# Attention scores of a small transformer layer: two heads per slot of 64 partitions each, maxima and exponentials in units of two banks

## The edit

Two heads share one slot of `qs` and one of `ks`, 64 partitions each; the zero fill is gone. Each score product contracts the 64 partitions of its head, and the two heads of a slot write two different banks. The ring of scores has two slots of two banks. A maximum, an exponential and a causal select each cover both banks. The rows of the maxima are written by two DMAs of SyncE's queue, where one of GpSimd's did it. The stack step fills two slots for each of queries and keys.

```diff
-PT_SLOTS = 10
+SLOTS = NH // 2
+PT_SLOTS = 5
+def rows_of(e):
+    return slice(ROWS * e, ROWS * (e + 1))
 def max_units(qt, hh):
     w = max(1, 512 // (P * (qt + 1)))
-    return [("max", qt, h, w) for h in range(HH * hh, HH * hh + HH, w)]
+    return [("max", qt, s, w) for s in range(PAIRS * hh, PAIRS * (hh + 1), w)]
 def exp_units(p, g):
-    for kt in range(2 * p + 2):
-        w = 4 if kt == 2 * p + 1 else 2
-        units += [("exp", p, g, kt, j, w) for j in range(0, 4, w)]
+    return [("exp", p, g, kt) for kt in range(2 * p + 2)]
-    "q": [("stack", i) for i in range(HH)],
+    "q": [("stack", i) for i in range(PAIRS)],
 WEAVE = """
-qqqhqchqmq qllmqmmhmc hhmcmmmhmc lmsmcmcmAm cAmAmsmmAa mAmAmmlmma haaAAmmham aAAaAammaa
-mAaaaamsaa aalmaammmB amlmmBaBBm bBamBmlmaB mmBmabbaBm amBasBBbBB balabbBBBb bBaBBbBbBb
-BbbBBbBbBB bbbbbbbbbb fbbfbfbfbf ffbffbffbf bbffbfffff ffffffffff fffffff
+qqhchqmqll mhmchhcmmh mclsmccmAm cAmsmAamAm lmahaaAmha aAAaamaamA aaaamsaaaa
+laammBalma BmbBamlaBm BmabbaamBa sBbBbalabb BBbbaBbBbB bbbBbBbBbb bbbbbbbbfb
+bfbfbfbfff bffbffbfbb ffbfffffff ffffffffff fffff
 """
-        bank = [... f"bank{i}", [P, 512], F32 ... for i in range(8)]
+        double = [... f"double{i}", [P, 2, 512], F32 ... for i in range(2)]
+        bank = [... f"bank{i}", [P, 512], F32 ... for i in range(4, 8)]
-        qs, ks = sb("qs", [P, NH, S], F32R), sb("ks", [P, HH, S], F32R)
+        qs, ks = sb("qs", [P, SLOTS, S], F32R), sb("ks", [P, SLOTS, S], F32R)
-        scores, general, weighted = ring("scores", (0, 1, 2, 3)), ring("general", (4, 5)), ring("weighted", (6, 7))
+        scores, general, weighted = ring("scores", double), ring("general", bank[0:2]), ring("weighted", bank[2:4])
+        mids = ring("mids", (double[0][:, 0, :], double[0][:, 1, :]))
...
         # TensorE, stack
-                        ins = T.matmul(ps[:, :], pick[:, which, a, :], parts[:, part, tile, :], start=(part == 0), stop=(part == 1))
+                        for u in range(2):
+                            ins = T.matmul(ps[:, u, :], pick[rows_of(u), which, b, :], parts[rows_of(u), part, tile, :], start=(part == 0), stop=(part == 1))
         # TensorE, maxima
-                T.matmul(ps[:, 0:w * n]..., identb[:, :], maskq..., start=True, stop=False, ...)
+                for e in range(2):
+                    T.matmul(ps[:, e, 0:w * n]..., identb[:, :], maskq..., start=True, stop=False, ...)
                 for i in range(w):
-                    ins = T.matmul(ps[:, i * n:(i + 1) * n], qs[:, h, qt * P:(qt + 1) * P], ks[:, key_tile(h), 0:n], ...)
+                    for e in range(2):
+                        ins = T.matmul(ps[:, e, i * n:(i + 1) * n], qs[rows_of(e), s0 + i, qt * P:(qt + 1) * P], ks[rows_of(e), s0 + i, 0:n], ...)
         # TensorE, exponentials
-                for i in range(w):
-                    ins = T.matmul(ps[:, i * n:(i + 1) * n], ks[:, key_tile(h), kt * P:(kt + 1) * P], qs[:, h, q0:q0 + n], start=True, ...)
+                for i in range(2):
+                    for e in range(2):
+                        ins = T.matmul(ps[:, e, i * n:(i + 1) * n], ks[rows_of(e), 2 * g + i, kt * P:(kt + 1) * P], qs[rows_of(e), 2 * g + i, q0:q0 + n], start=(i == 0), ...)
         # SyncE, was one DMA on GpSimd's queue
+                for e in range(2):
+                    sp.dma_start(qs[ROWS * e + ROW_M:ROWS * e + ROW_M + 2, PAIRS * hh:PAIRS * (hh + 1), HALF * p:HALF * (p + 1)].bitcast(F32),
+                                 mT[HH * e:HH * (e + 1), p, hh, :]).then_inc(shift_in[p][hh], 16)
         # GpSimd
-                    G.memset(by_pair[ROWS:P, :, 0, :, :].bitcast(F32), 0.0).then_inc(zeros_set, 1)
-                    G.memset(by_pair[0:ROWS, :, 1, :, :].bitcast(F32), 0.0).then_inc(zeros_set, 1)
         # ScalarE
-                A.activation(qs[0:ROWS, h, :], ps[0:ROWS, :], ACT.Copy)
-                A.activation(qs[ROWS:P, h + PAIRS, :], ps[ROWS:P, :], ACT.Copy).then_inc(free, 1)
+                A.activation(qs[:, PAIRS * (i // 2) + i % 2:PAIRS * (i // 2) + PAIRS:2, :], ps[:, :, :], ACT.Copy).then_inc(free, 1)
-                A.activation(pt[:, u % PT_SLOTS, 0:n], ps[:, 0:n], ACT.Exp, scale=DK ** -0.5).then_inc(free, 1)
+                A.activation(pt[:, u % PT_SLOTS, :, 0:n], ps[:, :, 0:n], ACT.Exp, scale=DK ** -0.5).then_inc(free, 1)
         # VectorE
+                step(V.tensor_tensor(twice[:, :], ident[:, 0:ROWS], ident[:, ROWS:P], ALU.add))
-                V.tensor_scalar(ks[:, i, :], ps[:, :], minus_ones[:, 0:1], None, ALU.add).then_inc(free, 1)
+                V.tensor_scalar(ks[:, PAIRS * (i // 2) + i % 2:PAIRS * (i // 2) + PAIRS:2, :], ps[:, :, :], minus_ones[:, 0:1], None, ALU.add).then_inc(free, 1)
-                V.tensor_reduce(top[:, qt, h0:h0 + w], ps[:, 0:w * n].rearrange("p (h n) -> p h n", h=w), AX_X, ALU.max).then_inc(free, 1)
+                dst = top[:, qt, 2 * s0:2 * (s0 + w)].rearrange("p (s e) -> p e s", e=2)
+                V.tensor_reduce(dst, ps[:, :, 0:w * n].rearrange("p e (s n) -> p e s n", s=w), AX_X, ALU.max).then_inc(free, 1)
```

More of the change, by code:

```diff
@@ L174, in use, with finish @@
         return self.banks[i], self.full[i]
-    def narrow(self, pe, width):
-        for i in range(width, self.width):
+    def finish(self, pe):
+        for i in range(self.width):
             pe.wait_ge(self.free[i], self.counts[i])
-        self.width = width
     def at(self, name):
@@ L226, in overlay @@
             return tensors
-        bank = [ctx.enter_context(nc.psum_tensor(f"bank{i}", [P, 512], F32)) for i in range(8)]
+        double = [ctx.enter_context(nc.psum_tensor(f"double{i}", [P, 2, 512], F32)) for i in range(2)]
+        bank = [ctx.enter_context(nc.psum_tensor(f"bank{i}", [P, 512], F32)) for i in range(4, 8)]
         ident, identb = sb("ident", [P, P]), sb("identb", [P, P], BF16)
@@ L290, in ring @@
         def ring(name, banks):
-            return Ring([bank[i] for i in banks], [sem(f"{name}_full{i}") for i in banks], [sem(f"{name}_free{i}") for i in banks])
-        scores, general, weighted = ring("scores", (0, 1, 2, 3)), ring("general", (4, 5)), ring("weighted", (6, 7))
-        tok_sums = (bank[6], bank[7])
-        ffn_sums = ((bank[2], bank[3]), (bank[6], bank[7]))
+            return Ring(banks, [sem(f"{name}_full{i}") for i in range(len(banks))], [sem(f"{name}_free{i}") for i in range(len(banks))])
+        scores, general, weighted = ring("scores", double), ring("general", bank[0:2]), ring("weighted", bank[2:4])
+        mids = ring("mids", (double[0][:, 0, :], double[0][:, 1, :]))
+        tok_sums = (bank[2], bank[3])
+        ffn_sums = ((double[1][:, 0, :], double[1][:, 1, :]), (bank[2], bank[3]))
         tok_w, cls_in, wqk_in_s, wv_in_s, w1_in_s, small_in, w2_in, lw_in = (
@@ L302, in build @@
         consts, dve_step = sem("consts"), sem("dve_step")
-        identb_ready, va_set, vcls_set, zeros_set = (sem(n) for n in ("identb_ready", "va_set", "vcls_set", "zeros_set"))
+        identb_ready, va_set, vcls_set = (sem(n) for n in ("identb_ready", "va_set", "vcls_set"))
         wtok_ready, wtok_hi_ready, wtok_split = sem("wtok_ready"), sem("wtok_hi_ready"), sem("wtok_split")
@@ L339, in qk_ring, with qk_bank @@
             return general if j < HT else scores
+        def qk_bank(j, ps):
+            return ps if j < HT else ps[:, 0, :]
         def zT_columns(half):
@@ L359, in g_slot, with by_parity @@
             return (NF * p + f) % G_SLOTS
-        by_pair = qs[:, :, :].rearrange("p (f u a) t -> p f u a t", f=2, u=2)
+        def by_parity(a):
+            return a.rearrange("p t (s e) -> p t e s", e=2)
         block = ctx.enter_context(nc.Block())
@@ L406, in qk @@
                 ps, full = qk_ring(j).use(pe, ("qk", j, half))
+                ps = qk_bank(j, ps)
                 cols = zT_columns(half)
@@ L416, in stack @@
             def stack(i):
-                half, a = i // PAIRS, i % PAIRS
-                if a == 0:
+                half, b = divmod(i, 2)
+                if b == 0:
                     pe.wait_ge(pick_set, len(BLOCKS))
@@ L482, in z2c, with max_unit @@
                 transposes(general, ("z2c",), [(lambda ps, k=k: ps[:, k * P:(k + 1) * P], z[:, CLS, k * P:(k + 1) * P]) for k in range(HT)])
-            def max_unit(qt, h0, w):
+            def max_unit(qt, s0, w):
                 n = P * (qt + 1)
[L486 to L490, removed]
+                for s in range(s0, s0 + w):
+                    i = 2 * (s // PAIRS) + s % 2
+                    scores.taken(pe, ("stack_q", i))
+                    scores.taken(pe, ("stack_k", i))
+                if (qt, s0) == (0, 0):
                     pe.wait_ge(identb_ready, 1)
                     pe.wait_ge(consts, 12)
-                ps, full = scores.use(pe, ("max", qt, h0, w))
-                T.matmul(ps[:, 0:w * n].rearrange("p (h n) -> p h n", h=w)[:, :, n - P:n], identb[:, :],
```

(73 more changed lines are left out.)

37 lines of the change are left out of this document (15 added, 22 removed).

## The computation

```
h = einsum('bhid,oi,od->bho', x, weighted_sum, weight)      # x: 8 x 512 x 256 x 4
h = concat([cls_tok, h])                                    # 513 tokens of 256
# attention: 16 heads of 16, causal
Q, K, V = heads(LN(h) @ WQ), heads(LN(h) @ WK), heads(LN(h) @ WV)
score = Q K^T / sqrt(16), masked above the diagonal
score = exp(score - max(score))
h = h + (score / sum(score)) V @ WO
# mixture: 8 experts of rank 64, the best 2 of each token
t = (LN(h) @ w1) * softmax(LN(h) @ router_w + router_b) * top2
h = h + gelu(t @ w2) @ lin2_w + lin2_b                      # hidden width 1,024
```

## The kernel as it stood

| what | value |
|---|---|
| time, median of 3 | 178.24 us |
| profiled execution: span | 177.2 us, slowest of 8 cores (173.7 to 177.2) |
| TensorE matmul busy | 144.3 us (81%) |
| VectorE busy | 106.9 us (60%) |
| ScalarE busy | 82.2 us (46%) |
| GpSimd busy | 60.5 us (34%) |
| granted TensorE clock, mean of the slowest core | 0.945 |
| chain of work that ended last | TensorE 61%, VectorE 20%, issue 7%, DMA 5% |

### One profiled run, no edit

One profiled execution on the slowest core, in us unless ns is written; L12 is line 12 of the kernel. 1 busy time (PEld: TensorE's weight loads), 2 busy tenths in 40 slices (PEclk: granted clock), 3 DMA queues, 4 the chain that ended last, 5 costly groups with the idle time before them and its releaser, 6 DMA issues.

```text
span 177.2 us, 2948 instructions; the slowest of 8 cores (173.7 to 177.2 us)
## 1 busy us (share of the span) xinstructions
PE 144.3 (81%) x1078; PEld 121.7 (69%) x1078; DVE 106.9 (60%) x235; ACT 82.2 (46%) x165; POOL 60.5 (34%) x71
## 2 busy tenths in 40 slices
PE   0079975609999996998449899999999999999990
PEld 0068964609976984674238587767699999899980
DVE  0379998895556899887994986522336447211110
ACT  2356523302499974783112531499752513253340
POOL 7225553790005244773930540193301060000000
PEclk9999999985999999999956996999999999999997
DMA  3699305990000000000000000000000000010001
GB/s 89 192 366 309 83 0 143 296 267 9 0 2 4 0 0 4 8 0 0 11 0 0 0 0 4 0 4 4 0 0 4 0 0 2 4 60 0 4 0 59
DMA packets 6190, 8.53 MB, mean 48 GB/s; under 512 B 1376, under 2 KB 4000, under 8 KB 6176
## 3 DMA queue, kind: packets, MB, share of 16 engines
q1 hardware_dynamic: 5600, 8.27, 15.1%
q0 software_dynamic: 576, 0.07, 0.3%
HBM read 7.75 MB, written 0.53 MB: 47 GB/s over the span
## 4 chain that ended last, share of the span: by engine, by line
PE 61%; DVE 20%; issue 7%; DMA 5%; ACT 1%; SPq 1%; POOL 1%; DVEq 1%; ACTq 0%
PE bank L372 31%; PE bank L518 6%; DMA x_raw<-in_x 5%; PE bank L539 5%; PE bank L379 5%; PE bank L427 5%; PE bank L499 4%; DVE z L937 4%; DVE top L1047 3%; PE bank L471 2%; DVE wtok_lo L978 2%; DVE pick L947 2%; PE bank L495 2%; DVE stats L926 1%; POOL rstd L690 1%
## 5 line engine op out<-in xcount | busy, mean ns | idle before, releaser
L859 ACT ACTIVATE pt<-bank 128x512 f32<-128x512 f32 x40 | 22.3, 602 | 23.3 <-PE bank L518 22.7
L1047 DVE TENSOR_REDUCE top<-bank 128x1 f32<-128x384 f32 (+3 forms) x44 | 26.2, 633 | 2.8 <-PE bank L499 2.7
L518 PE MATMUL bank<-qs,ks 128*128 128x256 f32 (+1 forms) x96 | 17.9, 303 | 6.6 <-DVE top L1047 5.1
L518 PEld LDWEIGHTS bank<-qs,ks 128*128 128x128 f32 x96 | 14.5, 198 | 10.7 <-issue 7.7
L1142 DVE TENSOR_TENSOR g_lo<-g,g_hi 128x258 fp32r<-128x258 f32 (+1 forms) x16 | 6.8, 427 | 22.5 <-ACT g_hi L895 22.5
L499 PE MATMUL bank<-ks,qs 128*128 128x128 f32 (+3 forms) x64 | 20.1, 394 | 0.0
L372 PE MATMUL bank<-wtok_hi,x_hi 128*128 128x256 f32 x32 | 11.1, 347 | 10.4 <-DVE x_lo L981 9.6
L372 PE MATMUL bank<-tT_hi,w_hi 128*128 128x258 f32 (+1 forms) x64 | 18.8, 294 | 0.4 <-DVE tT_lo L921 0.4
L372 PE MATMUL bank<-tT_lo,w_hi 128*128 128x258 f32 (+1 forms) x64 | 18.1, 283 | 0.0
L372 PE MATMUL bank<-tT_hi,w_lo 128*128 128x258 f32 (+1 forms) x64 | 18.0, 282 | 0.0
L893 ACT ACTIVATE g<-bank 128x258 f32<-128x258 f32 (+1 forms) x16 | 6.2, 386 | 24.7 <-PE bank L372 24.7
(11 more groups left out here) (156 smaller groups left out, 388.5 us busy)
## 6 DMA issues: line engine op xcount, KB each, us to landing
w_raw<-in_w SPq DMA_DIRECT2D x1, 2048.0 KB, 9.7
x_raw<-in_x SPq DMA_DIRECT2D x3, 512.0 KB, 9.7
lw_raw<-in_lw SPq DMA_DIRECT2D x1, 1024.0 KB, 13.1
x_raw<-in_x SPq DMA_DIRECT2D x2, 256.0 KB, 6.4
wqk_in<-in_wqk SPq DMA_DIRECT2D x1, 512.0 KB, 11.1
w_in<-in_w SPq DMA_DIRECT2D x1, 512.0 KB, 11.9
w_row<-in_w_row SPq DMA_DIRECT2D x1, 384.0 KB, 7.5
out_h<-outT SPq DMA_DIRECT2D x2, 129.0 KB, 2.9
```

The lines of the kernel that those rows point to most:

```text
L518: ins = T.matmul(ps[:, i * n:(i + 1) * n], ks[:, key_tile(h), kt * P:(kt + 1) * P], qs[:, h, q0:q0 + n], start=True, stop=True, skip_group ...
L859: A.activation(pt[:, u % PT_SLOTS, 0:n], ps[:, 0:n], ACT.Exp, scale=DK ** -0.5).then_inc(free, 1)
L1047: V.tensor_reduce(top[:, qt, h0:h0 + w], ps[:, 0:w * n].rearrange("p (h n) -> p h n", h=w), AX_X, ALU.max).then_inc(free, 1)
```

## On the chip

The kernel now needs 3.6% more time.

| | before | changed |
|---|---|---|
| time, median | 178.08 us (4 runs) | 184.44 us (183.03 to 185.65, 4 runs) |
| ratio | 1 | 1.0359, 95% interval 1.0299 to 1.0418 |
| profiled execution: span | 177.2 us | 181.2 us |
| TensorE busy | 144.3 us | 151.2 us |
| VectorE busy | 106.9 us | 95.7 us |

The account below looks back on a forecast made before the run. TensorE was taken to bound the stage from 47 to 125 us, except VectorE from 60 to 90 us. Sum: 178.2 - 4.4 - 2 - 3.4 + 2.5, about 171 us, 8 times in 10 between 163 and 179 us.

Parts of the forecast that it names:

- The halves overlap: Products on opposite array halves and different banks, in stacking and scores: expected to overlap like the value products, perhaps not fully.
- The stack products end 4.4 us earlier: Stacking products, 8.9 us with TensorE as the limit: overlap halves them, a gain of 4.4 us.
- The zero fills bring nothing, as they end well before the first maximum: Fills on GpSimd, before the maxima: removing them was counted as no gain.
- 22 fewer reductions give 3.4 us: Maxima on VectorE, the limit there: 44 instructions become 22 at 0.16 us each, same elements, a gain of 3.4 us.
- 2 us from the score products: Score products, 11.2 and 6.9 us, may halve; much lies where VectorE is the limit, so only 2 us counted.
- 2.5 us for a ring of two slots: Alternating maxima and exponentials: two slots instead of four make VectorE wait out refills, a charge of 2.5 us.
- The strongest way to slower, 184 us, by halves that do not overlap and waits for the refill of a slot: Wide maxima: 16 units lose up to 0.86 us each, 14 us, about 184 us; slower by over 1% given 0.15.

## Review

### Why the prediction was wrong

The main cause of the slowdown of 3.6% is what the products over 64 partitions cost in a kernel whose other products are 128 high. With the stack and score products 128 high again and everything else as changed, the kernel was 1.25% faster than the kernel before (interval 0.3% to 2.2%) instead of 3.6% slower: the halves lost 8.6 us, where the prediction had them win 6.4 us. The runs show two costs behind this loss that the sum did not have.

The first is the change of height: TensorE now alternates between products over 128 and over 64 partitions, 82 times where it never did before. In a stream of such products with nothing to wait for, each took 0.385 us instead of 0.215 us, 0.17 us for a change. With only the mask products made 64 high, which takes 28 of the 82 changes away and lets the two masks of a unit overlap, the kernel was 0.55% slower than the kernel before (interval 0.25% faster to 1.36% slower) instead of 3.6%: 5.4 us back at nearly the same clock, of which up to 2.5 us are the overlap of the masks. With 44 changes put into a version whose stack and score products stayed 128 high, the ratio rose from 0.9875 to 1.016. The Trainium skill, in "TensorEngine Tiling (Array Packing)", section "Key Properties", says that changing the tiling mode, not just the tile, drains TensorE. The traces agree: 0.03 us from mask to score product in one height, 0.15 us across the change.

The second is TensorE's clock. The mean granted clock of the slowest core fell from 0.945 to 0.856. Between 45 and 60 us the changed kernel ran at 0.57, after a stretch in which stack products overlapped in pairs and twelve 16-column products and waits stood between them; products that nobody had touched took twice as long there (twelve projections of values took 2.71 us instead of 1.43 us). With only the stack products 128 high again, which takes 4 of the 82 changes away, the clock held up to 62 us on seven of eight cores and the kernel was 1.3% slower than before instead of 3.6%: 4.0 us back, although the stack products had lost their overlap. With the score products 128 high as well, the clock was 0.96 to 0.99.

How the 8.6 us divide between the two is not settled. The changes come to 8 to 14 us by an estimate of 82 times 0.10 to 0.17 us, if all of them lie on the path. For the clock, take one minus the clock, times the span, as the time lost to it: in the mean of the eight cores 26 us now, 19 us with the stack products 128 high, 6 us with the score products too (10 us in the kernel before). The 4.0 us that came back for the first 7 us make an estimate of 0.6 us for each, so of 12 us for all 20. Against both stands what the overlap won, by an estimate up to 12 us: 57,344 columns at 0.11 us saved for 512. No run held the clock in the changed kernel without adding work. The cores of one execution give no better price: in the profiled one core 2 took 181.0 us at 0.840 and core 5 took 176.7 us at 0.893, 0.43 us for each us lost, but a line through the eight cores has a slope of 0.42 there and of -0.17 to 0.21 in the other three executions.

TensorE's clock did not follow how busy the profile calls it. The Trainium skill, in "TensorE: Matmul & The Clock Gate", section "What's actually happening", says that the clock is set by how busy the engine has been. Here the stream of 16-column products was busy 5.00 of 5 us and stood at 0.50, and the changed kernel was busy 13.6 of 15 us at 0.57; the measurement decides.

A gain that the prediction ruled out hides part of all this. In the kernel before, VectorE's normalisation of two tiles of tokens took 7.28 us beside GpSimd's zero fills, and 0.72 us where the fills were gone. The first stack product came 8.5 us earlier. From there to the last exponential the changed kernel lost 13.7 us, and the difference, 5.2 us, is nearly all of the 5.4 us by which its profiled span was longer (medians of the eight cores).

Point by point:

- *The halves overlap.* Right: alternating halves ran 48 products in 5 us, whole ones 23 or 24.
- *The stack products end 4.4 us earlier.* The busy time of the stack products fell from 8.9 to 6.4 us, by 2.5 us, but from the first to the last of them it took 11.8 us, as before (11.4 us). The step took the prices at full clock and never asked what TensorE's clock does when its work shrinks, although the kernel before had shown 0.79 after a stretch with TensorE busy 10.3 of 15 us. The stretch from 90 us on, with busy us and count of TensorE, its weight loads, VectorE, ScalarE and GpSimd, then the clock:

```profile
90.00:105.00 15.00, 13.46 (x76) 10.43 (x76) 11.97 (x27) 5.87 (x10) 4.74 (x6) 0.79 0.00 0
```

- *The zero fills bring nothing, as they end well before the first maximum.* Wrong: they do end at 39.8 us, but VectorE, and TensorE behind it, waited for them, and the stack began 8.5 us later than without them.
- *22 fewer reductions give 3.4 us.* Over-sized: the busy time of the reductions fell from 26.2 to 24.4 us, 1.8 us, and VectorE was no longer the limit; its idle time before them rose from 2.8 to 16.8 us, waiting for score products.
- *2 us from the score products.* This is the step that failed most: the sum had the columns of each product and nothing for the changes of height between mask, scores, and the transposes and projections around them.
- *2.5 us for a ring of two slots.* The ring is not what sets the changed kernel apart from the version with products 128 high, which has the same ring and was faster than the kernel before. But that version, too, took 4.5 us longer than the kernel before from the first stack product to the last exponential (83.7 and 79.2 us), with products of the same size, and VectorE's idle time before the reductions was 11.5 us instead of 2.8 us. The ring, the wide units and the new order share this; their parts were not measured.
- *The strongest way to slower, 184 us, by halves that do not overlap and waits for the refill of a slot.* The time was met, 184.44 us, by luck: the halves overlap, and the version in which they do not was faster.

### What to carry to other kernels

Before products are packed into halves of the array, count how often the order of the products changes height: each change cost 0.10 to 0.19 us here, about as much as or more than the 0.11 us that one overlapped 512-column product saves. Pack all neighbours (masks too) or put packed products in long runs. And price such a change at both clock levels: work taken off TensorE can come back as a lower clock on everything that is left. And a fill on an engine with time to spare is not free: look in the rows at what the other engines' instructions took while it ran.

### What the runs showed of the hardware

- Products over 64 partitions alone are neither faster nor slower than over 128: 24 and 23 in 5 us at 512 columns. Alternating halves in two banks doubled that: 48.
- A change of height costs 0.17 us at full clock in a stream of 512-column products. With the score products made 64 high in the kernel before, which brings 124 changes and no overlap, it took 210 us instead of 178 us, 18% more: by an estimate 124 x 0.17 = 21 us of TensorE's time went to the changes, part of it hidden, and from 75 to 90 us the clock stood at 0.50 with TensorE busy 14.9 of 15 us.
- A stream of 16-column products over all 128 partitions ran at the lower clock level although the engine never waited. On all eight cores together the 512-column streams of every kind held 1.00, but for short drops on two cores at the end of the mixed stream and for the start of the last stream, right behind the 16-column one, whose first 4 to 5 us ran at 0.50 on every core.
- Two VectorE instructions of 128x256 took 7.28 us together while GpSimd filled 64x4096 elements with zeros twice, 3.5 us each, and 0.72 us in the kernel without the fills. That the fills are the reason is read from the two traces; no run changed them alone.
